# Block transposes and DMAs for three of a step's seven key tiles, in one batch

## The edit

In steps 1 to 11 three key tiles of seven (the fifth to the seventh) go by block transposes and DMAs, where it was one. VectorE's transpose is now one instruction for each head: those of heads 0 to 2 stand at the end of the step before, that of head 3 where the single one stood. There are still 16 DMAs a step, each with three times the bytes; the blocks lie in SBUF so that a run of 512 bytes (4 heads of 32 numbers) is contiguous on both sides, where it was 128 bytes. They land in the buffer of the low part, which GpSimd then overwrites in place. ScalarE copies three moved tiles and GpSimd subtracts three, the first of them ahead of the low part of rope. TensorE turns four tiles in such a step instead of six, and reads the moved ones in runs of 32 numbers. For the room, rope's sine product has one buffer instead of two, with a wait for the sum before it, and the bias of the base map shares that buffer and is loaded near the end. On ScalarE one exponential of the next step moves ahead of the copy of the fourth tile. In the diff "..." marks what is left out.

```diff
+    MOVED = 3
+    FROM_MOVED = TV - MOVED
+
     def turned_until(s):
-        return s * TV - moved_until(s)
+        return s * TV - MOVED * moved_until(s)
+
+    def turned_in(s):
+        return FROM_MOVED if has_moved(s) else TV
+
+    def moved_tile(s, t):
+
+        return MOVED * moved_until(s) + t - FROM_MOVED
+
+    MOVED_TILES = [(s, t) for s in MOVED_STEPS for t in range(FROM_MOVED, TV)]
...
-        p_blocks, p_moved = sb("p_blocks", [P, H, P]), sb("p_moved", [P, H, P])
-        pM_hi, pM_lo = sb("pM_hi", [P, HP], F32R), sb("pM_lo", [P, HP], F32R)
-        moved_flat = p_moved[:].rearrange("p h k -> p (h k)")
+        p_blocks = sb("p_blocks", [P, MOVED, BLOCKS, H, BLOCK])
+        pM_hi, pM_lo = sb("pM_hi", [P, MOVED, HP], F32R), sb("pM_lo", [P, MOVED, HP], F32R)
+        pM_raw = pM_lo[:].bitcast(F32)
...
+        def used(m):
+
+            s, t = MOVED_TILES[m]
+            return (o_ready, s + 1) if t == TV - 1 else (pM_used, (MOVED - 1) * moved_until(s) + t - FROM_MOVED + 1)
...
-                sp.wait_ge(blocks_turned, moved_until(s) + 1)
+                sp.wait_ge(blocks_turned, H * (moved_until(s) + 1))
                 if moved_until(s):
-                    sp.wait_ge(pM_split, moved_until(s))
+                    sp.wait_ge(*used(MOVED * moved_until(s) - 1))
                 for a in range(BLOCKS):
                     for b in range(BLOCKS):
                         rows, to = slice(a * BLOCK, (a + 1) * BLOCK), slice(b * BLOCK, (b + 1) * BLOCK)
-                        sp.dma_start(p_moved[to, :, rows], p_blocks[rows, :, to]).then_inc(moved, 16)
+                        sp.dma_start(pM_raw[to, :, a * H * BLOCK:(a + 1) * H * BLOCK],
+                                     p_blocks[rows, :, b].rearrange("p t h r -> p t (h r)")).then_inc(moved, 16)
...
+                if s == STEPS - 3:
+
+                    sp.wait_ge(rope_sum, len(rope_order))
+                    sp.dma_start(bb, b_base.rearrange("(a n) -> a n", a=1).broadcast_to([P, E])).then_inc(consts_in, 16)
...
-            def moved_low(s):
-                pool.wait_ge(pM_hi_done, moved_until(s) + 1)
-                nc.gpsimd.tensor_tensor(pM_lo[:], moved_flat, pM_hi[:].bitcast(F32), ALU.subtract)\
-                    .then_inc(pM_split, 1)
-
-            ENDS = ((bias_hi, bias_lo, bb[:]), (br_hi[:], br_lo[:], br[:]), (rest_hi, rest_lo, y[:, 1, :]))
+            def moved_low(s, t):
+                m = moved_tile(s, t)
+                pool.wait_ge(pM_hi_done, m + 1)
+                nc.gpsimd.tensor_tensor(pM_lo[:, t - FROM_MOVED, :], pM_raw[:, t - FROM_MOVED, :],
+                                        pM_hi[:, t - FROM_MOVED, :].bitcast(F32), ALU.subtract).then_inc(pM_split, 1)
...
                     rotated(first)
+                    if has_moved(s):
+                        moved_low(s, FROM_MOVED)
                     qk_low(first)
                 if has_moved(s):
-                    moved_low(s)
+                    for t in range(FROM_MOVED + 1, TV):
+                        moved_low(s, t)
...
-                of_moved = has_moved(s) and t == TV - 1
-                hi, lo = (pM_hi[:], pM_lo[:]) if of_moved else (pT_hi[:, k % 2, :], pT_lo[:, k % 2, :])
-                pe.wait_ge(*((pM_hi_done, moved_until(s) + 1) if of_moved else (pT_hi_done, k + 1)))
+                of_moved = t >= turned_in(s)
+                m = moved_tile(s, t)
+                if of_moved:
+                    hi, lo = (b.rearrange("p (a h r) -> p h a r", a=BLOCKS, h=H)
+                              for b in (pM_hi[:, t - FROM_MOVED, :], pM_lo[:, t - FROM_MOVED, :]))
+                else:
+                    hi, lo = pT_hi[:, k % 2, :], pT_lo[:, k % 2, :]
+                pe.wait_ge(*((pM_hi_done, m + 1) if of_moved else (pT_hi_done, k + 1)))
                 nc.tensor.matmul(out_bank(s), v_hi[v], hi, start=t == 0, stop=False)
                 nc.tensor.matmul(out_bank(s), v_lo[v], hi, start=False, stop=False)
-                pe.wait_ge(*((pM_split, moved_until(s) + 1) if of_moved else (pT_split, k + 1)))
...
-                turn_p(s, 4)
+                if 4 < turned_in(s):
+                    turn_p(s, 4)
...
-            def moved_high(s):
+            def moved_high(s, t):
+                m = moved_tile(s, t)
                 act.wait_ge(moved, 16 * BLOCKS * BLOCKS * (moved_until(s) + 1))
-
-                act.wait_ge(o_ready, s)
-                nc.scalar.copy(pM_hi[:], moved_flat).then_inc(pM_hi_done, 1)
+                if m >= MOVED:
+
+                    act.wait_ge(*used(m - MOVED))
+                nc.scalar.copy(pM_hi[:, t - FROM_MOVED, :], pM_raw[:, t - FROM_MOVED, :]).then_inc(pM_hi_done, 1)
...
-                p_high(s, 3)
                 if more and not is_light(s):
                     exp(s + 1, 2)
+                p_high(s, 3)
                 if s == STEPS - 1:
                     std_1(0)
                 if more and is_light(s):
                     exp(s + 1, 2)
-                p_high(s, 4)
+                if 4 < turned_in(s):
+                    p_high(s, 4)
+                if has_moved(s):
+                    moved_high(s, FROM_MOVED)
...
-                p_high(s, 5)
+                for t in range(5, turned_in(s)):
+                    p_high(s, t)
                 if has_moved(s):
-                    moved_high(s)
-                else:
-                    p_high(s, 6)
+                    for t in range(FROM_MOVED + 1, TV):
+                        moved_high(s, t)
...
+                if r:
+
+                    dve.wait_ge(rope_sum, r)
                 if what == "k":
-                    to_cos, to_sin, bank = rope_a[:, r % 2, :], rope_s[:, r % 2, :], rope_bank(r)
...
-            def turn_blocks(s):
-                dve.wait_ge(normed, (s + 1) * H)
+            def turn_blocks(s, h):
+                dve.wait_ge(normed, s * H + h + 1)
                 dve.wait_ge(moved, 16 * BLOCKS * BLOCKS * moved_until(s))
-                nc.vector.transpose(p_blocks[:], p[:, s % 2, :, KEYS - P:]).then_inc(blocks_turned, 1)
+                nc.vector.transpose(p_blocks[:, :, :, h, :].rearrange("p t b r -> p (t b) r"),
+                                    p[:, s % 2, h, FROM_MOVED * P:].rearrange("p (n r) -> p n r", r=BLOCK))\
+                    .then_inc(blocks_turned, 1)
...
-                    turn_blocks(s)
+                    turn_blocks(s, H - 1)
...
+                if has_moved(s + 1):
+                    for h in range(H - 1):
+                        turn_blocks(s + 1, h)
```

More of the change, by code:

```diff
@@ L152, in attention_ffn @@
         stage = [sb(f"stage{i}", [P, STAGE]) for i in range(2)]
-        rope_a, rope_s = sb("rope_a", [P, 2, BANK]), sb("rope_s", [P, 2, BANK])
+        rope_a, rope_s = sb("rope_a", [P, 2, BANK]), sb("rope_s", [P, BANK])
         cos_sb, sin_sb = sb("cos_sb", [P, S]), sb("sin_sb", [P, S])
@@ L158, in attention_ffn @@
         row_sum, row_inv = sb("row_sum", [P, 2, H]), sb("row_inv", [P, 2, H])
-        bb = sb("bb", [P, E])
         br, inv_rank = sb("br", [P, NEXP]), sb("inv_rank", [P, NEXP])
@@ L178, in attention_ffn @@
         x_raw = p_flat[:, 2 * H * KEYS - C * S:].rearrange("p (a c t) -> p a c t", a=2, c=C)
-        p_blocks, p_moved = sb("p_blocks", [P, H, P]), sb("p_moved", [P, H, P])
-        pM_hi, pM_lo = sb("pM_hi", [P, HP], F32R), sb("pM_lo", [P, HP], F32R)
-        moved_flat = p_moved[:].rearrange("p h k -> p (h k)")
+        p_blocks = sb("p_blocks", [P, MOVED, BLOCKS, H, BLOCK])
+        pM_hi, pM_lo = sb("pM_hi", [P, MOVED, HP], F32R), sb("pM_lo", [P, MOVED, HP], F32R)
+        pM_raw = pM_lo[:].bitcast(F32)
         gated = rope_a
+        bb = rope_s[:]
         rest_hi, rest_lo = k_hi[:, G % 2, 0:E], k_lo[:, G % 2, 0:E]
@@ L208, in attention_ffn @@
         pT_ready, pT_hi_done, pT_split = sem("pT_ready"), sem("pT_hi_done"), sem("pT_split")
-        blocks_turned, moved, pM_hi_done, pM_split = (sem("blocks_turned"), sem("moved"), sem("pM_hi_done"),
-                                                      sem("pM_split"))
+        blocks_turned, moved, pM_hi_done, pM_split, pM_used = (sem("blocks_turned"), sem("moved"), sem("pM_hi_done"),
+                                                               sem("pM_split"), sem("pM_used"))
         o_ready, oT_hi_done, oT_split = sem("o_ready"), sem("oT_hi_done"), sem("oT_split")
@@ L360, in _ @@
                 .then_inc(consts_in, 16)
-            sp.dma_start(bb[:], b_base.rearrange("(a n) -> a n", a=1).broadcast_to([P, E])).then_inc(consts_in, 16)
             i = len(start_splits)
@@ L412, in rotated @@
                 pool.wait_ge(rope_sin, r + 1)
-                nc.gpsimd.tensor_tensor(rope_a[:, r % 2, :], rope_a[:, r % 2, :], rope_s[:, r % 2, :], ALU.add)\
+                nc.gpsimd.tensor_tensor(rope_a[:, r % 2, :], rope_a[:, r % 2, :], rope_s[:], ALU.add)\
                     .then_inc(rope_sum, 1)
@@ L433, in norm @@
                                         ALU.mult, ALU.mult).then_inc(normed, 1)
```

(36 more changed lines are left out.)

## The computation

```python
q = q * cos + _rotate_half(q) * sin
k = k * cos + _rotate_half(k) * sin
scores = jnp.einsum('bhqd,bhkd->bhqk', q, k) / jnp.sqrt(128)
scores = jnp.where((jnp.abs(i - j) < 128)[None, None], -jnp.inf, scores)
attn = jax.nn.softmax(scores, axis=-1)
out = jnp.einsum('bhqk,bhkd->bhqd', attn, v)
x = _layernorm(x + out.transpose(0, 2, 1, 3).reshape(B, S, H * D) @ Wo.T)
x = _layernorm(x + ffn(x))      # base map, sparsemax router, 8 experts of rank 16
```

## Where the time went without the edit

| | before |
|---|---|
| median of 3 runs | 429.39 us (428.69 to 429.82) |
| profiled execution, its own time | 429.96 us |
| its span on the slowest core | 428.2 us (cores 422.8 to 428.2) |
| TensorE, matmuls busy | 409.7 us, 96% |
| VectorE busy | 284.3 us, 66% |
| GpSimd busy | 274.8 us, 64% |
| ScalarE busy | 210.0 us, 49% |
| transposes of p on TensorE (L599) | 404, 10% of the chain that ended last |
| DMAs of the moved tile (p_moved<-p_blocks) | 176 of 16 KB, 1.8 us from issue to landing |
| packets of DMA under 512 bytes | 26688 of 35296 |

### One profiled run, no edit

One profiled execution on the slowest core, in us unless ns is written; L12 is line 12 of the kernel. 1 busy time (PEld: TensorE's weight loads), 2 busy tenths in 40 slices (PEclk: granted clock), 3 DMA queues, 4 the chain that ended last, 5 costly groups with the idle time before them and its releaser, 6 DMA issues.

```text
span 428.2 us, 6541 instructions; the slowest of 8 cores (422.8 to 428.2 us)
## 1 busy us (share of the span) xinstructions
PE 409.7 (96%) x2390; PEld 355.2 (83%) x2390; DVE 284.3 (66%) x571; ACT 210.0 (49%) x366; POOL 274.8 (64%) x252
## 2 busy tenths in 40 slices
PE   5986999999999999999999999999999997999995
PEld 2884989888988899888988899888988895787785
DVE  3499896758575775757575765757575755756654
ACT  4212365545464555545463646535563644556421
POOL 1493788856587767756587767757586854557800
PEclk8898999999999999999999999999999999899999
DMA  7952041230422312230423113221323120111001
GB/s 187 325 136 90 2 119 55 67 83 12 99 69 33 110 26 98 69 80 13 113 57 90 54 22 106 65 78 18 107 61 87 51 98 0 51 50 51 0 2 49
DMA packets 35296, 30.85 MB, mean 72 GB/s; under 512 B 26688, under 2 KB 27200, under 8 KB 35264
## 3 DMA queue, kind: packets, MB, share of 16 engines
q1 hardware_dynamic: 35264, 30.43, 26.0%
HBM read 27.01 MB, written 0.52 MB: 64 GB/s over the span
## 4 chain that ended last, share of the span: by engine, by line
PE 87%; DVE 4%; DMA 3%; issue 2%; ACT 2%; POOL 0%; SPq 0%; DVEq 0%; ACTq 0%
PE ps_t L599 10%; PE ps_m L525 9%; PE ps_m L527 9%; PE ps_m L526 9%; PE ps_s L525 7%; PE ps_s L527 6%; PE ps_s L526 6%; PE ps_o L623 6%; PE ps_o L620 6%; PE ps_o L621 6%; DMA p<-in_xT 3%; PE ps_m L638 3%; PE ps_m L639 3%; PE ps_m L643 3%; DVE rope_s L1047 1%
## 5 line engine op out<-in xcount | busy, mean ns | idle before, releaser
L856 ACT CAST pT_hi<-ps_t 128x512 fp32r<-128x512 f32 x101 | 57.2, 584 | 102.3 <-PE ps_t L599 102.3
L432 POOL TENSOR_SCALAR p<-p,row_inv 128x896 f32<-128x896 f32 x64 | 65.6, 1029 | 60.8 <-DVE row_inv L1092 60.8
L1097 DVE TENSOR_TENSOR pT_lo<-ps_t,pT_hi 128x512 fp32r<-128x512 f32 x101 | 69.6, 689 | 23.8 <-ACT pT_hi L856 23.2
L850 ACT ACTIVATE p<-p,neg_max 128x896 f32<-128x896 f32 x64 | 67.0, 1047 | 32.6 <-DVE neg_max L1087 32.5
L1084 DVE CUSTOM_DVE_ANT_0 p<-ps_s,mask 128x896 f32<-128x896 f32 x64 | 68.9, 1077 | 4.1 <-PE ps_s L527 4.1
L599 PEld LDWEIGHTS ps_t<-ident,p 128*128 128x128 f32 x404 | 49.5, 141 | 11.4 <-POOL p L432 0.3
L599 PE MATMUL ps_t<-ident,p 128*128 128x128 f32 x404 | 58.4, 274 | 0.0
L525 PE MATMUL ps_s<-k_hi,q_hi 128*128 128x512 f32 (+1 forms) x128 | 50.6, 395 | 3.9 <-DVE q_lo L1070 3.3
L527 PE MATMUL ps_s<-k_hi,q_lo 128*128 128x512 f32 (+1 forms) x128 | 47.9, 374 | 0.0
L526 PE MATMUL ps_s<-k_lo,q_hi 128*128 128x512 f32 (+1 forms) x128 | 47.7, 373 | 0.0
L620 PE MATMUL ps_o<-pT_hi,v_hi 128*128 128x512 f32 x94 | 40.2, 428 | 2.2 <-DVE oT_lo L1108 2.2
(11 more groups left out here) (266 smaller groups left out, 1024.0 us busy)
## 6 DMA issues: line engine op xcount, KB each, us to landing
stage<-in_wq SPq DMA_DIRECT2D x18, 512.0 KB, 4.0
stage<-in_wo SPq DMA_DIRECT2D x16, 512.0 KB, 4.6
p_moved<-p_blocks SPq DMA_DIRECT2D x176, 16.0 KB, 1.8
stage<-in_wk SPq DMA_DIRECT2D x8, 256.0 KB, 4.2
stage<-in_wv SPq DMA_DIRECT2D x4, 512.0 KB, 4.5
p<-in_xT SPq DMA_DIRECT2D x4, 256.0 KB, 6.0
p<-in_xT SPq DMA_DIRECT2D x2, 512.0 KB, 9.8
stage<-in_wv SPq DMA_DIRECT2D x2, 256.0 KB, 7.0
```

Source lines behind the costliest of these rows:

```text
L432: nc.gpsimd.tensor_scalar(p[:, s % 2, h, :], p[:, s % 2, h, :], row_inv[:, s % 2, h:h + 1], 1.0, ALU.mult, ALU.mult).then_inc(normed, 1)
L850: nc.scalar.activation(p[:, s % 2, h, :], p[:, s % 2, h, :], ACT.Exp, bias=neg_max[:, s % 2, h:h + 1], scale=SCALE, accum_out=row_sum[:, s ...
L856: nc.scalar.copy(pT_hi[:, k % 2, :], ps_t[:, k % 2, :]).then_inc(pT_hi_done, 1)
L1097: nc.vector.tensor_tensor(pT_lo[:, k % 2, :], ps_t[:, k % 2, :], pT_hi[:, k % 2, :].bitcast(F32), ALU.subtract).then_inc(pT_split, 1)
```

## Timing with the edit

Run time went down by 0.67%.

The changed kernel takes 426.33 us (median), the kernel before 429.39 us: the ratio is 0.9933, 95% interval 0.9922 to 0.9945, 2.9 us faster where 6.6 us were forecast.

The account below looks back on a forecast made before the run. The prediction took TensorE to set the time in the changed steps: 429.4 us less 9.6 for the transposes removed, plus 3 for delays through ScalarE and GpSimd, gives 422.8 us, range 418.5 to 428.5.

Parts of the forecast that it names:

- What leaves TensorE's queue there is gained, unless another engine becomes late for it: In the changed steps TensorE fills the whole step and the chain of waits never leaves it, so work removed there is gained.
- the term of 9.6 us: TensorE, 11 steps: eight transposes (two key tiles) fewer a step, 0.87 us each step on the chain, 9.6 us saved.
- VectorE and ScalarE keep about the same work and have idle time: A block transpose and a copy replace each subtraction and copy dropped on these two engines; no time was counted for it.
- GpSimd's queue of 6.2 us just fits: GpSimd, after the rope sum at 209.6: subtractions and normalisation take 6.2 us, ending about 215.8, wanted at 216.0 us.
- 0.2 to 0.4 us lost in every step as ScalarE stands in front of the batch, 3 us in all: ScalarE's copy of moved tiles precedes rope and values, which slip with GpSimd's queue; 0.2 to 0.4 us a step, about 3.
- The way to the other side: Threefold bytes land 2 us later; ScalarE and GpSimd delay TensorE 1 to 1.3 us in 11 steps: 432 us; slower 0.13.

## Looking back

### Why the change brought 2.9 us and not 6.6

**Main cause.** Taking two more key tiles from TensorE does free 0.87 us of its queue in each of 11 steps, 9.6 us in all. But the transposes of one of the two, 0.44 us, stood between a rope projection and the projection of the values. The values can't start until VectorE's three rope products, 2.1 us, have read the PSUM bank. From the last rope matmul to the first value matmul it was 2.49 us before and 2.49 us after; the freed time became a wait of 0.37 us for the matmul, and of 0.8 us (0.2 before) for its weight load, which overlaps with it. With two tiles moved instead of three, so that these transposes are back, the 11 steps took 257.58 us on cores without a late batch against 262.35 before, a whole tile's 4.8 us, and the kernel 424 us; with the third tile the steps without a late batch come to 258.03, and the kernel takes 426.3 us. With one rope product left out in both kernels, the same change saves 0.79 to 0.87 us in such a step instead of 0.37 to 0.43.

**Second cause.** Batches of DMAs that land late. The last DMA of a batch took 3 us or more from issue to landing in 10 of 88 batches before the change (8 cores, 11 steps), up to 4.1 us, and in 12 of 88 after it, up to 4.8 us, so late landings are not new. Before, every step with such a batch was regular. What is new is the deadline: ScalarE asks for the first moved tile ahead of rope and values, at about 13 us of the step, where it asked for the single one after them, at 19.5. An ordinary batch comes at 15 us and costs nothing, since GpSimd gets to it at 16.6 us. A landing of 4.8 us held ScalarE for 5.1 us, GpSimd for 2.2 us, and made one step 25.05 instead of 23.37 us. That adds 0.5 to 3.1 us to the 11 steps, by core (258.56 to 261.09 instead of 258.03 us), and the slowest core sets the time. With only half of the DMAs in a batch, all steps were regular on all cores, and the ratio to the kernel before went from 0.9933 to 0.9901. That takes away late issue and half of the bytes together; that the deadline matters rests on the late batches that cost nothing before the change.

Point by point:

- "What leaves TensorE's queue there is gained, unless another engine becomes late for it", and with it the term of 9.6 us: here the prediction failed. The price of the transposes was right, but one engine was already exactly on time: VectorE with the rope products. Before the change the weight load behind them waited 0.2 us in each of the 11 steps, 2.0 us in all, while the matmuls showed no idle time; leaving one rope product out of the kernel before made its steps 0.2 us shorter. The prediction looked for slack in the queues that got new work (GpSimd, ScalarE) and not at the waits behind the removed work. Of the term of 9.6 us, 4.3 us were gained in steps without a late batch (262.35 - 258.03).
- VectorE and ScalarE keep about the same work and have idle time: right in the sums, 284.3 to 281.4 and 210.0 to 213.4 us busy. But VectorE's idle time lies elsewhere in the step; at the rope products TensorE waits for it.
- GpSimd's queue of 6.2 us just fits: right. It ends 0.93 us ahead of need in an ordinary step. With the fourth head's scores put ahead of the wait for rope and the batch halved, which removes both losses, the step fell to 22.97 and 23.21 us with all its subtractions in place.
- 0.2 to 0.4 us lost in every step as ScalarE stands in front of the batch, 3 us in all: the size is near what the slowest cores lost (up to 3.1 us), but by luck, as the mechanism is another. The ordinary step loses nothing there; one to four steps on a core lose 0.1 to 1.7 us each.
- The way to the other side, a batch 2 us later in each of the 11 steps and 432 us: single batches were that late, not all of them; a DMA of three times the bytes in 512-byte runs takes 2.0 instead of 1.8 us to land in the median.
- The single sine buffer of rope: no wait of VectorE for it shows; its rope products still start when TensorE's projection is done.

What stays open: why single DMAs land at 3 to 4.8 us, which wasn't tried. They have a place: of the 12 late last DMAs after the change 8 are in step 3, one on each core, and of the 10 before it 8 are in step 9, again one on each core. SyncE issues the load of the next weights (512 KB in step 3) right behind the batch; no run moved it. Where the 2.9 us lie can be told. Between the two profiled slowest cores the steps explain 1.4 us (262.35 to 260.94), and the other 1.5 us lie ahead of step 1, which began at 73.58 and 72.12 us. But these beginnings range from 68.2 to 73.6 us over the cores of the kernel before alone. On the mean of the eight cores the span fell by 3.0 us (426.2 to 423.2) in these executions and the 11 steps by 2.7 (262.35 to 259.64), and with the batch halved the mean span fell by 4.3 us, as the steps did. So the gain lies in the steps, and which core comes out slowest is in part chance.

### What to carry to other kernels

Before work is taken off the bounding engine, look at what stands behind it in the queue: if the next instruction waits for another engine, the removed work was its cover, and only the slack beyond that wait is gained. Look at the weight loads' waits too, since a matmul row can be full while its loads already wait. And when a transfer's consumer moves forward in an in-order queue, compare its new deadline with the latest landing of the trace, not with the median.

### What the runs showed of the hardware

- Sixteen SBUF-to-SBUF DMAs of 48 KB in 512-byte runs land at 2.0 us (median) against 1.8 us for 16 KB in 128-byte runs, and take the same time to issue, 10.0 to 12.1 us after and 10.0 to 12.0 us before. The packets of the whole kernel's queue took 32.1% of the 16 engines' time instead of 26.0%, for 36.2 instead of 30.4 MB.
- The tail matters more: 3.1 to 4.8 us at most on each core, in the kernel before, the one after and all six variants, while the median stays at 1.8 to 2.0 us.
- A matmul whose operand is read in 16 runs of 32 numbers takes 0.40 us like the contiguous one, and starts at the same spacing of 0.23 us.
- With the scores of the fourth head moved ahead of the wait for rope, TensorE once stood idle for 1.9 us within 3 us; its granted clock was then 0.72 on average over 6.2 us, with matmuls 0.43 us apart instead of 0.23 (1.2 instead of 2.4 GHz). Idle for 0.9 us at the same place, in the kernel after, it stayed at 1.00.
